# Copying the first head group's queries from two DMA queues, and entering the PSUM ring two banks further on

**Trace summary.** One profiled execution on the slowest core, in us unless ns is written; L12 is line 12 of the kernel. 1 busy time (PEld: TensorE's weight loads), 2 busy tenths in 40 slices (PEclk: granted clock), 3 DMA queues, 4 the chain that ended last, 5 costly groups with the idle time before them and its releaser, 6 DMA issues.

```text
span 1456.7 us, 28293 instructions
## 1 busy us (share of the span) xinstructions
PE 1384.6 (95%) x8114; PEld 1070.1 (73%) x8114; DVE 957.2 (66%) x2632; ACT 865.1 (59%) x1994; POOL 555.4 (38%) x693
## 2 busy tenths in 40 slices
PE   6698999999999999999888999999999999999997
PEld 4565777677776767767556777787887888888885
DVE  5687879888798797987766666666653333343432
ACT  1589989889888888888984322222212444443442
POOL 3342332423424243241244432333324555555552
PEclk9799999999999999999999999999999999999999
DMA  5444545455454654544455222222237778885542
GB/s 198 136 117 141 149 137 177 139 176 147 137 185 123 185 149 139 168 137 144 120 179 185 98 84 87 88 87 87 88 116 212 183 195 239 216 194 108 104 82 38
DMA packets 146070, 206.63 MB, mean 142 GB/s; under 512 B 35455, under 2 KB 73087, under 8 KB 145922
## 3 DMA queue, kind: packets, MB, share of 16 engines
q1 hardware_dynamic: 124562, 166.72, 36.8%
q0 software_dynamic: 17952, 33.64, 12.2%
q10 hardware_dynamic: 3408, 4.46, 0.9%
HBM read 105.49 MB, written 69.35 MB: 120 GB/s over the span
## 4 chain that ended last, share of the span: by engine, by line
PE 82%; DVE 6%; ACT 4%; issue 3%; SPq 3%; DMA 2%; POOL 1%; DVEq 0%; POOLq 0%; ACTq 0%
PE psum L1409 13%; PE psum L1411 13%; PE psum L1410 12%; PE psum L637 12%; PE psum L727 7%; PE psum L748 6%; PE psum L682 4%; PE psum L683 4%; PE psum L684 4%; ACT a_probs L544 2%; PE psum L1476 2%; SPq L350 2%; PE psum L652 2%; DVE a_probs L884 1%; ACT a_probsT L550 1%
## 5 line engine op out<-in xcount | busy, mean ns | idle before, releaser
L544 ACT ACTIVATE a_probs<-a_probs,a_low 128x512 f32<-128x512 f32 x512 | 366.7, 716 | 90.5 <-DVE a_low L884 88.0
L884 DVE CUSTOM_DVE_ANT_0 a_probs<-psum,a_bias 128x512 f32<-128x512 f32 x512 | 346.3, 685 | 88.2 <-PE psum L727 85.3
L637 PE MATMUL psum<-a_ident,a_probs 128*128 128x128 f32 x2048 | 310.8, 275 | 10.5 <-ACT a_probsT L550 5.1
L637 PEld LDWEIGHTS psum<-a_ident,a_probs 128*128 128x128 f32 x2048 | 246.3, 141 | 82.0 <-ACT a_probs L544 28.2
L727 PE MATMUL psum<-a_kT,a_q_stack 128*128 128x512 f32 x512 | 248.3, 486 | 12.1 <-DVE a_low L884 5.7
L550 ACT ACTIVATE a_probsT<-psum 128x512 f32<-128x512 f32 x376 | 217.9, 580 | 3.4 <-PE psum L637 2.7
L1278 POOL DMA_INDIRECT out<-b_y,b_pairs_sb x71 | 112.6, 1586 | 149.7 <-DMA out<-b_y,b_pairs_sb 88.5
L470 POOL CAST a_w_hi<-a_w_raw 128x256 fp32r<-128x256 f32 x96 | 41.2, 430 | 325.6 <-DMA w_halves<-a_w_lo 153.9
L1714 DVE SCALAR_TENSOR_TENSOR b_v_hidden<-b_v_hidden,psum 128x256 f32<-128x256 f32 x71 | 29.9, 421 | 165.5 <-ACT b_v_hidden L1374 165.5
L1409 PE MATMUL psum<-b_w,b_vT_hi 128*128 x284 | 117.3, 413 | 0.0
L748 PE MATMUL psum<-a_probsT,a_v 128*32 128x512 f32 x1024 | 116.7, 595 | 0.5 <-ACT a_probsT L550 0.5
(11 more groups left out here) (202 smaller groups left out, 3056.3 us busy)
## 6 DMA issues: line engine op xcount, KB each, us to landing
b_w<-w_halves SPq DMA_DIRECT2D x16, 1536.0 KB, 10.0
a_q_stack<-a_qT_hi SPq DMA_DIRECT2D x256, 64.0 KB, 2.0
a_q_stack<-a_qT_lo SPq DMA_DIRECT2D x256, 64.0 KB, 2.0
w_halves<-a_w_hi SPq DMA_DIRECT2D x96, 128.0 KB, 2.0
w_halves<-a_w_lo SPq DMA_DIRECT2D x96, 128.0 KB, 1.9
a_ctx_in<-in_ctx SPq DMA_DIRECT2D x32, 256.0 KB, 3.2
a_xT_in<-in_x_turned SPq DMA_DIRECT2D x32, 256.0 KB, 2.8
a_x_in<-in_x SPq DMA_DIRECT2D x32, 256.0 KB, 3.0
```

The costliest lines, as they stand in the source:

```text
L544: nc.scalar.activation(probs[:, h % 2, t], probs[:, h % 2, t], ACT.Exp, bias=low[:, h % H, t:t + 1], scale=-1.0, accum_out=total[:, h // G ...
L637: last = nc.tensor.transpose(out[:, P * i:P * (i + 1)], src(i), identity[:])
L884: nc.vector.tensor_tensor_reduce(probs[:, h % 2, t], psum[:, t % 2], bias[:, t], 1.0, HUGE, ALU.add, ALU.min, low[:, h % H, t:t + 1]).then ...
```

**Starting point.**

| | us |
|---|---|
| time, median of 3 | 1456.84 (1455.56 to 1457.73) |
| the profiled execution | 1458.51 |
| its span | 1456.7 |
| TensorE busy in the span | 1384.6 (95%) |
| VectorE busy | 957.2 (66%) |
| ScalarE busy | 865.1 (59%) |
| GpSimd busy | 555.4 (38%) |

**Task.**

```python
x = x + xattn(layernorm(x), ctx, ctx, mask, wq, wk, wv, wo)
# in xattn:
Q = rope((query @ wq).reshape(B, L, 16, 32).transpose(0, 2, 1, 3))
K = rope(repeat(key @ wk, 8 heads each)); V = repeat(key @ wv)
scores = where(mask == 0, -1e9, Q @ K^T / sqrt(32))
out = softmax(scores) @ V          # -> (B, L, 512)
return out @ wo
x = x + ffn(layernorm(x))          # router, 8 experts, shared expert
```

**Modification.** In "start" each user of the PSUM ring is put two places further on, so qT 4 lies in bank 4 and qT 5 in bank 7. The 16 copies of the first group, before all issued by the SyncE queue after both `qT_hi` and `qT_lo` are there, are split: SyncE issues the two copies of head 0 that read `qT_hi` as soon as that is there, then one `qT_lo` copy of head 0, then all of heads 2 and 3; ScalarE's queue issues the last copy of head 0 and the four of head 1.

```diff
     def ring_bank(part, kind, i):
-        return RING[(start if part == "start" else line).index((kind, i)) % len(RING)]
+        return RING[(start.index((kind, i)) + 2 if part == "start" else line.index((kind, i))) % len(RING)]
@@ on_sync
+        def copy_queries(j, r):
+            part = qT_hi if r < 2 else qT_lo
+            sp.dma_start(q_stack[DK * r:DK * (r + 1), j].bitcast(F32), part[DK * j:DK * (j + 1)].bitcast(F32)).then_inc(stacked[j], 16)
@@ on_sync, body, part "start"
                 load_piece(0, 0)
                 load_piece(0, 1)
-                for j in range(GH):
-                    stack(b, HG, j)
+                sp.wait_ge(s["qT_rounded"], 1)
+                copy_queries(0, 0)
+                copy_queries(0, 1)
+                sp.wait_ge(s["qT_split"], 1)
+                copy_queries(0, 2)
+                for j in (2, 3):
+                    for r in range(4):
+                        copy_queries(j, r)
                 return
@@ on_scalar, body, part "start"
                 turned_q(part, b, HG)
+                act.wait_ge(s["qT_split"], 1)
+                for j, r in ((0, 3), (1, 0), (1, 1), (1, 2), (1, 3)):
+                    part_of = qT_hi if r < 2 else qT_lo
+                    act.dma_start(q_stack[DK * r:DK * (r + 1), j].bitcast(F32), part_of[DK * j:DK * (j + 1)].bitcast(F32)).then_inc(stacked[j], 16)
                 for t in range(TT):
                     exp(b, H, t)
```

**After the run.** Change in run time: -0.13%.

| | before | after |
|---|---|---|
| time, median of 22 executions each, us | 1456.64 | 1454.56 |
| lowest to highest, us | 1453.87 to 1458.17 | 1453.00 to 1457.98 |
| profiled execution, us | 1458.51 | 1456.28 |
| its span, us | 1456.7 | 1454.5 |
| TensorE busy, us | 1384.6 | 1384.8 |

The ratio is 0.9987, with a 95% interval of 0.9981 to 0.9993: 1.9 us less, between 1.0 and 2.8. This ratio, like those of the experiments, is worked out over all executions and is not the quotient of the two medians; a difference in microseconds is the ratio's, taken of the median before. It is a small gain, but clear of zero. TensorE's busy time is the same within 0.2 us, so the gain is idle time.

What follows compares the result with a forecast made beforehand. Between 40 and 54 us no engine was busy throughout; a hand-over from ScalarE and VectorE through the copies to the scores bound it. Terms 1.4 + 0.94 + 0 to 0.5, about 2.5 us, took 1456.84 to 1454.3 us, range 1452.2 to 1456.3.

Steps and rivals of the forecast that it cites:

- First scores about 1.4 us earlier: Head 0's copies, from 41.30 us: rounded ones issued from about 40.5, ScalarE issuing the last, bring first scores 1.4 us earlier.
- The exps, not the copies, end ScalarE's wait before it rounds the second group, 2.3 us earlier: Second group: last copy lands near 49 us, so six exps end the wait; 1.4 + 0.94, about 2.3 us earlier.
- The ring is worth little, 0 to 0.5 us, as VectorE bounds what follows: Units 0 and 1: TensorE's 2.17 us wait mostly filled, worth little alone because VectorE behind it is full.
- It may avoid the clock of 0.50 after the idle time: TensorE after its idle time: the ring change may avoid the 0.50 clock, worth at most some tenths while VectorE bounds.
- Later stages take the gain over unchanged: After the hand-over: later stages, bound by TensorE, take over the sum of about 2.5 us unchanged.

**Why the prediction was right.**

The forecast was 1454.3 us, in a range of 1452.2 to 1456.3; the median is 1454.56. As a difference, 2.5 us less was forecast and 1.9 measured (1.0 to 2.8). The main cause of the gain is that the first group's 16 copies land earlier, because those of the rounded part (`qT_hi`) are issued at once and because two queues share the 16. With these copies changed and the PSUM ring entered as before, the kernel took 0.998 of the time before (0.997 to 0.999), 2.9 us less. Its hand-over, the moment at which VectorE forms the rest (`qT_lo`) of the second group of queries, came 11.31 us after ScalarE began to round the first group, against 13.83 before and 11.29 with the whole change. With the ring changed and the copies left, the ratio was 1.0009 (0.9997 to 1.0021).

- **First scores about 1.4 us earlier.** They came 1.47 us earlier, counted from the rounding. With the rounded part at once but all copies on one queue they came 0.84 us earlier, so the early issue gave a little more than half. At the hand-over it gives less: with these copies and the old ring ScalarE still waited 0.91 us for the last copy, and 0.88 of the 2.54 us were gained. The larger part there needs the second queue.
- **The exps, not the copies, end ScalarE's wait before it rounds the second group, 2.3 us earlier.** ScalarE's wait of 0.94 us for a copy is gone, and the second group's rest came 2.54 us earlier. The terms were right to about 0.2 us.
- **The ring is worth little, 0 to 0.5 us, as VectorE bounds what follows.** TensorE's wait of 2.17 us is gone and it runs two units ahead (it had been unit 1 alone that waited; unit 0 was turned at 50.84 us without a wait in the kernel before). VectorE's fourth copy of transposed exps is 2.54 us earlier with the whole change and 2.37 with the copies alone: 0.17 us for the ring. The times (1.9 us less with the ring, between 1.0 and 2.8, and 2.9 without, between 1.5 and 4.4) don't resolve so little. In 56 to 58 us of the trace after, TensorE was busy 1.02 of 2.00 us and VectorE 1.96.
- **It may avoid the clock of 0.50 after the idle time.** The granted clock stayed at 0.50 (1.2 GHz) until 54 us, was 0.94 in 54 to 56 and 1.00 (2.4 GHz) from 56 on; before, it had been granted in full while TensorE was idle near 53 us, and fell again to 0.50 in 56 to 58 and 0.66 in 58 to 60. VectorE bounds there, and its steps had already moved by about 2.5 us with the copies alone, where the clock was still 0.50 in 54 to 56 us, so little of the gain can be the clock's.
- **Later stages take the gain over unchanged.** With 16 more copies put ahead of the first group's, the hand-over was 7.47 us later and the kernel 7.1 us slower (4.8 to 9.3). The 2.54 us of the trace and the 1.9 us of the times (1.0 to 2.8) agree with that. So do the other five kernels, though four of them differ from before by no more than the noise: with the hand-over 2.52 and 0.88 us earlier they took 2.9 us less (1.5 to 4.4) and 0.6 less (2.0 less to 1.0 more), with it unchanged 1.5 more (0.1 less to 3.1 more), and with it 0.74 and 1.89 us later 0.1 more (1.2 less to 1.5 more) and 1.3 more (0.4 less to 3.1 more). In all seven the interval of the time holds the shift of the hand-over. A single pair of traces can't show it: the lead of the trace after over the one before, read at the start of the same products, is 1.4 us at 100 us into the span, 0.2 at 649, and 2.2 at the end.

What the prediction did not see is a risk in the ring. With the ring changed and the copies issued as before, the last of the 16 copies took 3.88 us from issue to landing instead of 1.99, and the hand-over came 1.89 us later than before. With the ring changed and early copies on one queue, the copy took 3.58 us and the hand-over came at 14.57 us; with the old ring and the same copies, at 12.95. With the ring changed, the copies left and TensorE held back by one wait until the second group's rest is formed, the copy took 1.99 us again and the hand-over came at 13.83 us. So it is TensorE's running ahead that makes the copy late; why it does is argued from the traces and not isolated. In the whole change this costs nothing at the hand-over: the last copies land 2.0 us after their issue, near 49.6 us, and TensorE starts to run ahead at 51.41. So the two halves are not independent: the second queue also keeps the copies out of the way of what the ring shift brings forward.

**What to carry to other kernels.**

Where a product waits for a set of small copies, count their issue time on the queue (here about 0.64 us from one to the next, 16 in a row); issue what is ready at once, use a second queue whose engine is idle just then (ScalarE's here), and look for what ends last after that, here the exps (ScalarE's exponentials of the first score tiles). Freeing the engine that is busiest on average is worth little where another bounds the stretch (here 0.17 us of a wait of 2.17). To learn whether a shift at the beginning reaches the end, add a large delay there and read the slope, since a gain of 2 us drowns in single traces; and compare steps inside a trace from a common event, here ScalarE's first rounding, not from its start.

**What the runs showed of the hardware.**

- A piece of program came over the DMA engines as one packet of 0.02 MB that took 1.0 to 1.5 us of one engine (6.0% to 9.2% of sixteen engines in 1 us). It came at 51 to 53 us in the three kernels in which TensorE ran ahead, and at 54 to 59 in the four others without extra copies. Whose program it is was inferred from which engine was running, not read from the trace.
- In the two kernels where it fell among the last copies (the ring changed alone, and the ring changed with early copies on one queue), the last copy took 3.88 and 3.58 us, against 1.98 to 1.99 in four kernels without that, and SyncE's issue of the second load behind the copies took 1.93 and 1.50 us instead of about 0.45. The Trainium skill, "DMA: Bandwidth & Descriptors", section "Queues, rings and completion order", says that each DMA engine takes turns between its queues only at packet boundaries; its section "Why a DMA increments its semaphore by 16 and not by 1" says that a copy is complete only when every engine that shares it has reported. By that one long packet on one engine is enough to make a whole copy late. The traces agree roughly in size: 1.5 and 1.1 us of packet in these two kernels against 1.9 and 1.6 us of delay, so 0.4 to 0.5 us of each delay is left over. No run here shows on which engine the late part lay.
- A 64 KB copy within SBUF took 0.59 us to issue, and one of the same size from SBUF to HBM 0.43 us (median): sixteen of these, put ahead of the others, delayed the first scores by 7.45 us, 0.47 us each.
